# Scaling the attention result instead of the probabilities: 1/sum spread, turned and multiplied into P times V

## The chip, the cores and the metric

The kernel runs on one core of a Trainium2 chip. A core has a matrix engine (TensorE, PE in the rows; its weight loads are PEld), VectorE (DVE), ScalarE (ACT), GpSimd (POOL) and SyncE (SP), which run their own instruction streams and meet at semaphores. The metric is the device time in microseconds (us) of one execution; lower is better.

## What is computed

A macaron block in float32 over x of shape 16 x 256 x 128: a feed-forward layer with top-1 routing over 8 experts, then self-attention, then the feed-forward layer again. The change touches the attention alone:

```python
q, k = rope(q), rope(k)                       # 16 heads of 64, T = 256
attn = softmax(einsum('bhqd,bhkd->bhqk', q, k) / 8, axis=-1)
out  = einsum('bhqk,bhkd->bhqd', attn, v)     # 16 batches
out  = out.transpose(0, 2, 1, 3).reshape(B, T, H * hd) @ Wo
```

## The kernel before

All code is written engine by engine, and the order of an engine's instructions is the order in which its function issues them; nothing is rearranged later. Attention goes batch by batch (16), a batch has two halves, and a half has four slots (`s` = 0 to 3). A slot `g` = 4 * half + s stands for one pair of heads (`x` = 0, 1); so a batch has 8 slots and the kernel 128. Batches 1 to 4 and 5 to 14 are loops, the first and the last are written out. Between batches 4 and 5 the statistics of the remaining rows are finished; batches 1 to 4 also carry `dve_rest`, four small VectorE operations (lines 616 and 1101) in each of the slots 6 and 7.

The pair of slot g travels through three slots:

- In slot g TensorE computes the scores (line 805), VectorE the negated row maximum (L1072), ScalarE the exponential with its row sums into `E` and `total` (L980), and VectorE the reciprocal (L1078). VectorE then multiplies `E` of head 0 by it (L1082) and GpSimd `E` of head 1 (L1188).
- In slot g + 1 TensorE turns both scaled `E` (`pe_turn_e`, L814, four 128 x 128 transposes for each head), with one other piece of work between the two heads, since both go through the same PSUM bank; ScalarE copies each out to `ET` (L973; the buffer of odd pairs lies in `w_raw`).
- In slot g + 2 TensorE multiplies by V into the first 256 columns of PSUM bank 5 (`pe_pv`, L827), and ScalarE copies that to `OT`, which lies in `shared` (L968). Each `pe_pv` waits until the `OT` copy of the pair before it is done (`ot_set`).

Around these, TensorE has projections of q, k and v (L786, three passes each, over high and low parts), transposes of the rotated q and k (L794), of the normalised x (L780), and the output product with `Wo` (L833, in slot 2). VectorE has the two rope products of a projected tile (L1055 `rot_u`, L1058 `rot_w`), which GpSimd adds (L1181), and copies of q and k (L1065). The order on VectorE in a slot is: maximum; rope 1, rope 3 or the q/k copies; reciprocal and scaling of `E`; rope 0 or rope 2, or the small work. In slot 6 TensorE waits for rope 3 before its second projection:

```python
            elif s == 2 and half == 1 and prep:
                pe.wait_ge(rope_w, 4 * tau + 4)
                pe_project(pe, 0, 5, 7)
```

and after it comes `pe_pv` of slot 4's pair. In slot 0 the projection behind `pe_pv` waits for a q/k copy of VectorE (`qk_set`).

Of the kernel before, what the change touches and what calls it, by code (L numbers as in the profile page):

```python
# [22 lines left out]
ALU = mybir.AluOpType  # L23
# [62 lines left out]
def macaron_kernel(nc, x, wq, wk, wv, wo, wr, br, w1, b1, w2, b2, consts, out):  # L86
# [9 lines left out]
    with ExitStack() as ctx:  # L96
# [60 lines left out]
        total = sb("total", [P, 2, 2, QT])  # L157
        recip = sb("recip", [P, 2, 2, QT])
        E = sb("E", [P, 2, 2, QT, SEQ])
# [94 lines left out]
        recip_set = sem("recip_set")  # L254
        dve_prob_set = sem("dve_prob_set")
        pool_prob_set = sem("pool_prob_set")
        et_mm = sem("et_mm")
# [502 lines left out]

        T_BANK, PV_BANK, LAST_WO_BANK = 4, 5, 7
        NP = HEADS // 2
        REST_AT = 1 + PT // 4
# [45 lines left out]
        def pe_turn_e(pe, b, g, x):  # L809
            pe.wait_ge((dve_prob_set, pool_prob_set)[x], NP * b + g + 1)  # L810
            wait(pe, et_set, HEADS * b + 2 * g + x)
            for kt in range(QT):
                for t in range(QT):
                    mm = pe.transpose(bank[T_BANK][:, kt * SEQ + t * P:kt * SEQ + (t + 1) * P],  # L814
                                      E[:, g % 2, x, t, kt * P:(kt + 1) * P], ident)
            mm.then_inc(et_mm, 1)

        def pe_pv(pe, b, g):
            half, j = g // PAIRS, g % PAIRS
            pe.wait_ge(et_set, HEADS * b + 2 * g + 2)  # L820
            if j == 0:
                pe.wait_ge(v_set, 4 * b + 2 * half + 2)
            wait(pe, ot_set, NP * b + g)
            for kt in range(QT):
                for x in range(2):
                    i = 2 * j + x
                    mm = pe.matmul(bank[PV_BANK][HEAD * x:HEAD * x + HEAD, 0:SEQ], V[:, half, kt, i * HEAD:(i + 1) * HEAD],  # L827
                                   ET[g % 2][:, x, kt * SEQ:(kt + 1) * SEQ], start=(kt == 0), stop=(kt == QT - 1))
# [135 lines left out]
        def act_ot(act, b, g):  # L964
            act.wait_ge(pv_mm, NP * b + g + 1)
            if g == 0:
                wait(act, wo_mm, QT * b)
            act.activation(OT[:, g, :], bank[PV_BANK][:, 0:SEQ], ACT.Copy).then_inc(ot_set, 1)  # L968

# [105 lines left out]
        def dve_recip(dve, b, g):  # L1075
            p = g % 2
            dve.wait_ge(exp_set, NP * b + g + 1)
            dve.reciprocal(recip[:, p, :, :].rearrange("p x t -> p (x t)"),  # L1078
                           total[:, p, :, :].rearrange("p x t -> p (x t)")).then_inc(recip_set, 1)
            dve.wait_ge(recip_set, NP * b + g + 1)  # L1080
            for t in range(QT):
                ins = dve.tensor_scalar(E[:, p, 0, t, :], E[:, p, 0, t, :], recip[:, p, 0, t:t + 1], None, ALU.mult)  # L1082
            ins.then_inc(dve_prob_set, 1)

# [19 lines left out]
        def dve_slot(dve, b, half, s, first, last, rest):  # L1104
# [25 lines left out]
            elif s == 3 and half == 0:  # L1130
                if not first:
                    dve_measure(dve, b - 1)
                if not last:
                    dve_x_lo(dve, b + 1)
            if rest and half == 1 and s >= 2:
                dve_rest(dve, b, 2 * (s - 2))
# [15 lines left out]
        def attention_vector(dve):  # L1152
# [14 lines left out]
            with dve.Fori(REST_AT, BATCH - 1) as b:  # L1167
                dve_batch(dve, b)
            dve_batch(dve, BATCH - 1, last=True)
            dve.wait_ge(ffn[1].measured, TILES - QT)  # L1170
            route(dve, ffn[1], 1, 0)
# [11 lines left out]

        def pool_prob(pool, b, g):
            p = g % 2
            pool.wait_ge(recip_set, NP * b + g + 1)
            for t in range(QT):
                ins = pool.tensor_scalar(E[:, p, 1, t, :], E[:, p, 1, t, :], recip[:, p, 1, t:t + 1], None, ALU.mult)  # L1188
            ins.then_inc(pool_prob_set, 1)

        def pool_batch(pool, b, first=False, last=False):
            for half in range(2):
                for s in range(PAIRS):
# [3 lines left out]
                    if not (first and g < 1):  # L1197
                        pool_prob(pool, *behind(b, g, 1))
                    if first:
# [6 lines left out]
        def attention_gpsimd(pool):  # L1206
# [5 lines left out]
            for b in range(1, BATCH):  # L1212
                pool_batch(pool, b, last=b == BATCH - 1)
            pool_prob(pool, BATCH - 1, NP - 1)

# [106 lines left out]
```

## Time and profile before

| | us |
|---|---|
| median of 3 executions | 1105.23 (1103.8 to 1111.07) |
| the profiled execution's own time | 1110.59 |
| its span | 1108.8 |
| TensorE / VectorE / ScalarE / GpSimd busy in the span | 969.4 / 851.2 / 561.0 / 554.2 |
| granted TensorE clock, mean | 0.948 of full |

The attention stage runs from about 173 to 945 us of the span. Busy times of TensorE are of overlapping, pipelined records; the start of one group to the start of the next is what a group takes from the engine's time, while the mean length of a record includes its latency.

### The profile page before, as it was taken

The numbers are of one execution on the slowest core, as the hardware profiler recorded it, in microseconds if no ns is written. First come the engines' busy times: TensorE is split into PE (matmuls) and PEld (weight loads), VectorE is DVE, ScalarE is ACT, GpSimd is POOL, SyncE is SP. The second block draws the span as 40 slices with busy tenths as digits, with TensorE's granted clock in tenths as the row PEclk, the third lists the DMA queues.
The fourth block names the chain that finished last, engine by engine and source line by source line (L and its number), as shares of the span: only waits on it lengthen the run. The fifth ranks groups of instructions, "written<-read, shape, count | busy, mean of one in ns | idle before, by whom it ended". The sixth has DMA issues, their size and how long they took to land.

```text
span 1108.8 us, 23871 instructions
## 1 busy us (share of the span) xinstructions
PE 969.4 (87%) x6449; PEld 711.3 (64%) x6450; DVE 851.2 (77%) x2176; ACT 561.0 (51%) x1719; POOL 554.2 (50%) x526
## 2 busy tenths in 40 slices
PE   3479997789999998999999999999999996679984
PEld 3469985566666665665666666666666564669873
DVE  7557797888888987788877888878878873567775
ACT  1223333566666665666566566565656664223321
POOL 0571414875555654546555565555655551460372
PEclk9679998999999998999999999999999996679997
DMA  9832321000000000000000000000000000032224
GB/s 232 254 94 63 89 56 22 20 11 1 0 0 0 1 0 0 1 0 0 0 0 0 0 0 0 0 0 0 0 0 0 0 1 1 29 84 66 67 77 136
DMA packets 52966, 36.16 MB, mean 33 GB/s; under 512 B 8736, under 2 KB 47680, under 8 KB 52928
## 3 DMA queue, kind: packets, MB, share of 16 engines
q1 hardware_dynamic: 48576, 26.80, 9.5%
q0 software_dynamic: 4352, 8.94, 2.6%
q8 instruction: 13, 0.21, 0.1%
q14 instruction: 25, 0.20, 0.1%
HBM read 19.95 MB, written 15.77 MB: 32 GB/s over the span
## 4 chain that ended last, share of the span: by engine, by line
PE 60%; DVE 15%; ACT 9%; issue 9%; POOL 5%; DMA 2%; DVEq 1%; ACTq 0%; SPq 0%; POOLq 0%
PE bank L814 10%; PE bank L827 9%; PE bank L786 8%; PE bank L805 8%; PE bank L368 5%; PE bank L833 5%; PE bank L347 5%; ACT E L980 4%; PE bank L357 3%; PE bank L794 3%; ACT ET L973 2%; DVE negmax L1072 2%; DVE rot_u L1055 2%; DVE E L1082 2%; DVE rot_w L1058 2%
## 5 line engine op out<-in xcount | busy, mean ns | idle before, releaser
L1188 POOL TENSOR_SCALAR E<-E,recip 128x256 f32<-128x256 f32 x256 | 248.3, 979 | 242.1 <-DVE recip L1078 242.1
L980 ACT ACTIVATE E<-bank,negmax 128x256 f32<-128x256 f32 x512 | 234.7, 477 | 11.7 <-DVE negmax L1072 10.0
L1181 POOL TENSOR_TENSOR w_raw<-rot_u,rot_w 128x512 f32<-128x512 f32 x128 | 163.4, 1279 | 115.5 <-DVE rot_w L1058 113.0
L814 PE MATMUL bank<-con,E 128*128 128x128 f32 x1024 | 168.7, 288 | 36.0 <-ACT w_raw L973 15.1
L1072 DVE TENSOR_REDUCE negmax<-bank 128x2 f32<-128x512 f32 x256 | 164.0, 681 | 34.1 <-PE bank L805 32.0
L814 PEld LDWEIGHTS bank<-con,E 128*128 128x128 f32 x1024 | 109.8, 142 | 113.5 <-issue 36.7
L1082 DVE TENSOR_SCALAR E<-E,recip 128x256 f32<-128x256 f32 x256 | 150.0, 627 | 4.5
L805 PE MATMUL bank<-qk 64*128 64x256 f32 x1024 | 145.2, 402 | 0.3 <-DVE qk L1065 0.3
L639 DVE TENSOR_SCALAR shared<-bank,b_col 128x128 f32<-128x128 f32 x384 | 108.2, 344 | 38.1 <-PE bank L357 33.9
L973 ACT ACTIVATE w_raw<-bank 128x512 f32<-128x512 f32 x128 | 77.5, 605 | 113.5 <-PE bank L814 113.5
L973 ACT ACTIVATE ET<-bank 128x512 f32<-128x512 f32 x128 | 77.7, 607 | 107.8 <-PE bank L814 107.8
L465 ACT ACTIVATE shared<-bank 128x512 f32<-128x512 f32 x96 | 57.3, 597 | 132.8 <-PE bank L347 131.4
L805 PEld LDWEIGHTS bank<-qk 64*128 64x128 f32 x1024 | 88.2, 186 | 50.5 <-issue 37.7
L1065 DVE COPY qk<-bank 128x512 f32<-128x512 f32 x128 | 87.4, 687 | 33.6 <-PE bank L794 33.6
L368 PE MATMUL bank<-W,shared 128*128 x768 | 102.7, 277 | 6.7 <-DVE shared L639 6.3
L786 PE MATMUL bank<-w_hi,xT_hi 128*128 128x512 f32 x192 | 94.1, 490 | 16.6 <-DVE rot_w L1058 14.4
L980 ACT ACTIVATION_READ_ACCUMULATOR E<-bank,negmax 128x1 f32 x512 | 108.1, 211 | 0.0
L723 POOL DMA_INDIRECT grouped_x<-XN,place x64 | 64.4, 1007 | 83.3 <-DVE place L599 64.7
L368 PEld LDWEIGHTS bank<-W,shared 128*128 128x128 f32 x768 | 93.3, 192 | 9.3 <-issue 9.2
L1055 DVE TENSOR_TENSOR rot_u<-bank,con 128x512 f32<-128x512 f32 x128 | 87.1, 681 | 11.5 <-PE bank L786 11.3
L752 POOL DMA_INDIRECT XN<-grouped_y,place x48 | 46.4, 966 | 88.5 <-DMA grouped_y<-Y 75.6
L1058 DVE TENSOR_TENSOR rot_w<-bank,con 128x512 f32<-128x512 f32 x128 | 86.6, 677 | 0.0
(112 smaller groups left out, 1571.8 us busy)
## 6 DMA issues: line engine op xcount, KB each, us to landing
grouped_y<-Y SPq DMA_DIRECT2D x72, 64.0 KB, 1.6
XG<-grouped_x SPq DMA_DIRECT2D x48, 64.5 KB
XG<-grouped_x SPq DMA_DIRECT2D x48, 64.0 KB
X<-in_x SPq DMA_DIRECT2D x4, 512.0 KB, 6.9
out<-X SPq DMA_DIRECT2D x8, 256.0 KB, 4.3
grouped_x<-blank SPq DMA_DIRECT2D x1, 1548.0 KB, 20.3
grouped_x<-blank SPq DMA_DIRECT2D x1, 1536.0 KB, 8.9
E<-in_w SPq DMA_DIRECT2D x1, 1024.0 KB, 16.9
```

What stands on the lines that cost most here:

```text
L368: mm = pe.matmul(bank[5 + p][:, 0:D], HT[:, p, c, :], W2[:, bass.ds(e2 * (FC * D) + c * D, D)], start=(c == 0), stop=(c == FC - 1))
L786: mm = pe.matmul(bank[at][:, :], xs[:, t * P:(t + 1) * P], ws[:, 2 * kind + half, :], start=(a == 0), stop=(a == 2))
L805: mm = pe.matmul(bank[2 * p + x][:, t * SEQ:(t + 1) * SEQ], qk[rows, half, j, 0, t * P:(t + 1) * P], qk[rows, half, j, 1, :], start=True, ...
L814: mm = pe.transpose(bank[T_BANK][:, kt * SEQ + t * P:kt * SEQ + (t + 1) * P], E[:, g % 2, x, t, kt * P:(kt + 1) * P], ident)
L973: act.activation(ET[g % 2][:, x, :], bank[T_BANK][:, :], ACT.Copy).then_inc(et_set, 1)
L980: ins = act.activation(E[:, p, x, t, :], bank[2 * p + x][:, t * SEQ:(t + 1) * SEQ], ACT.Exp, bias=negmax[:, p, x, t:t + 1], accum_out=tota ...
L1055: dve.tensor_tensor(rot_u[:, pb, :].rearrange("p (h d) -> p h d", d=HEAD), src.rearrange("p (h d) -> p h d", d=HEAD), table(kind, 0, t).un ...
L1058: dve.tensor_tensor(rot_w[:, pb, :].rearrange("p (h j d) -> p h j d", j=2, h=HALF)[:, :, ::-1, :], src.rearrange("p (h j d) -> p h j d", j ...
L1072: dve.tensor_reduce(negmax[:, p, x, :], bank[2 * p + x][:, :].rearrange("p (t s) -> p t s", t=QT), AX.X, ALU.max, negate=True).then_inc(ma ...
L1082: ins = dve.tensor_scalar(E[:, p, 0, t, :], E[:, p, 0, t, :], recip[:, p, 0, t:t + 1], None, ALU.mult)
L1181: pool.tensor_tensor(rot[:, m // QT, m % QT, :], rot_u[:, m % 2, :], rot_w[:, m % 2, :], ALU.add).then_inc(rot_set, 1)
L1188: ins = pool.tensor_scalar(E[:, p, 1, t, :], E[:, p, 1, t, :], recip[:, p, 1, t:t + 1], None, ALU.mult)
```

## The change

`E` stays unscaled. The reciprocals (2 row tiles x 2 heads, 4 numbers in each partition) are written by VectorE with the row tile outermost; GpSimd spreads each over 64 columns in one copy (`pool_spread`), into a 128 x 256 stretch of the buffer `XG`, which the attention doesn't use otherwise; TensorE turns that by two 128 x 128 transposes into columns 256 to 511 of PSUM bank 5, just ahead of the product with V; and when ScalarE has copied the product to `OT` (now signalled by `ot_out`), VectorE multiplies `OT` in place by the turned reciprocals (`dve_ot`) and gives `ot_set`. `dve_ot` of slot g - 2 stands at the end of VectorE's slot g, ahead of `dve_rest`. Two scalings of 128 x 256 on VectorE and two on GpSimd leave each slot. `pe_turn_e` waits for the exponential alone.

```diff
-        recip = sb("recip", [P, 2, 2, QT])
+        recip = sb("recip", [P, 2, QT, 2])
...
+        spread = tuple(XG[:, :, :].rearrange("p r d -> p (r d)")[:, k * SEQ:(k + 1) * SEQ] for k in range(2))
...
         def pe_turn_e(pe, b, g, x):
-            pe.wait_ge((dve_prob_set, pool_prob_set)[x], NP * b + g + 1)
+            pe.wait_ge(exp_set, NP * b + g + 1)
...
+            pe.wait_ge(spread_set, NP * b + g + 1)
             wait(pe, ot_set, NP * b + g)
+            for t in range(QT):
+                pe.transpose(bank[PV_BANK][:, SEQ + t * P:SEQ + (t + 1) * P], spread[g % 2][:, t * P:(t + 1) * P], ident)
             for kt in range(QT):
...
-            act.activation(OT[:, g, :], bank[PV_BANK][:, 0:SEQ], ACT.Copy).then_inc(ot_set, 1)
+            act.activation(OT[:, g, :], bank[PV_BANK][:, 0:SEQ], ACT.Copy).then_inc(ot_out, 1)
...
-            dve.reciprocal(recip[:, p, :, :].rearrange("p x t -> p (x t)"),
-                           total[:, p, :, :].rearrange("p x t -> p (x t)")).then_inc(recip_set, 1)
-            dve.wait_ge(recip_set, NP * b + g + 1)
-            for t in range(QT):
-                ins = dve.tensor_scalar(E[:, p, 0, t, :], E[:, p, 0, t, :], recip[:, p, 0, t:t + 1], None, ALU.mult)
-            ins.then_inc(dve_prob_set, 1)
+            wait(dve, spread_set, NP * b + g - 1)
+            dve.reciprocal(recip[:, p, :, :].rearrange("p t x -> p x t"), total[:, p, :, :]).then_inc(recip_set, 1)
+
+        def dve_ot(dve, b, g):
+            dve.wait_ge(ot_out, NP * b + g + 1)
+            dve.tensor_tensor(OT[:, g, :], bank[PV_BANK][:, SEQ:2 * SEQ], OT[:, g, :], ALU.mult).then_inc(ot_set, 1)
...
+            if not (first and g < 2):
+                dve_ot(dve, *behind(b, g, 2))
             if rest and half == 1 and s >= 2:
...
-        def pool_prob(pool, b, g):
-            p = g % 2
+        def pool_spread(pool, b, g):
             pool.wait_ge(recip_set, NP * b + g + 1)
-            for t in range(QT):
-                ins = pool.tensor_scalar(E[:, p, 1, t, :], E[:, p, 1, t, :], recip[:, p, 1, t:t + 1], None, ALU.mult)
-            ins.then_inc(pool_prob_set, 1)
+            wait(pool, pv_mm, NP * b + g - 1)
+            pool.tensor_copy(spread[g % 2].rearrange("p (t x d) -> p t x d", t=QT, x=2),
+                             recip[:, g % 2, :, :].unsqueeze(3).to_broadcast([P, QT, 2, HEAD])).then_inc(spread_set, 1)
```

In the last batch `dve_ot` of slots 4 and 5 stands ahead of that batch's extra VectorE work (the statistics and normalisation for the second feed-forward layer), and that of the last two pairs behind the batch.

Where the instructions move, on TensorE: slot 6 of the loop over batches 5 to 14, from the transposes of head 1 to the next scores. The REGISTER_ALU lines work out semaphore values. Before:

```order
L814 MATMUL bank<-con,E 128x128 x4
L886 REGISTER_ALU
L786 MATMUL bank<-w_hi,xT_hi 128x512
L786 MATMUL bank<-w_lo,xT_hi 128x512
L786 MATMUL bank<-w_hi,xT_lo 128x512
L822 REGISTER_ALU
L827 MATMUL bank<-ET,V 64x256 x4
L800 REGISTER_ALU
L805 MATMUL bank<-qk 128x256 x4
```

The same place in the changed kernel (its line numbers are shifted; `XG` is the spread reciprocals):

```order
L815 MATMUL bank<-con,E 128x128 x4
L890 REGISTER_ALU
L787 MATMUL bank<-w_hi,xT_hi 128x512
L787 MATMUL bank<-w_lo,xT_hi 128x512
L787 MATMUL bank<-w_hi,xT_lo 128x512
L823 REGISTER_ALU
L827 MATMUL bank<-con,XG 128x128 x2
L831 MATMUL bank<-ET,V 64x256 x4
L801 REGISTER_ALU
L806 MATMUL bank<-qk 128x256 x4
```

Two transposes have come in ahead of the product with V, and nothing has left.

On VectorE, the same loop, from the reciprocal of slot 5 to rope 3 of slot 6. Before:

```order
L1078 RECIPROCAL recip<-total 128x4
L1082 TENSOR_SCALAR E<-E,recip 128x256 x2
L1052 REGISTER_ALU
L768 REGISTER_ALU
L1055 TENSOR_TENSOR rot_u<-bank,con 128x512
L1058 TENSOR_TENSOR rot_w<-bank,con 128x8x2x32
L1070 REGISTER_ALU
L1072 TENSOR_REDUCE negmax<-bank 128x2 x2
```

After (`shared` is `OT`):

```order
L1083 RECIPROCAL recip<-total 128x2x2
L1056 REGISTER_ALU
L769 REGISTER_ALU
L1059 TENSOR_TENSOR rot_u<-bank,con 128x512
L1062 TENSOR_TENSOR rot_w<-bank,con 128x8x2x32
L1087 TENSOR_TENSOR shared<-bank,shared 128x256
L1074 REGISTER_ALU
L1076 TENSOR_REDUCE negmax<-bank 128x2 x2
```

The scaling of `E` ahead of rope 2 is gone, and the product on `OT` stands between rope 2 and the next maximum.

On VectorE, slot 6 of the loop over batches 1 to 4, which has the rest work. Before:

```order
L1078 RECIPROCAL recip<-total 128x4
L1082 TENSOR_SCALAR E<-E,recip 128x256 x2
L616 ISA x2
L616 SCALAR_TENSOR_TENSOR X<-XN,half_gate,X 128x128
L1100 REGISTER_ALU
L1101 ISA
L1101 BN_STATS stats<-X 128x6
```

After:

```order
L1083 RECIPROCAL recip<-total 128x2x2
L1087 TENSOR_TENSOR shared<-bank,shared 128x256
L616 ISA x2
L616 SCALAR_TENSOR_TENSOR X<-XN,half_gate,X 128x128
L1104 REGISTER_ALU
L1105 ISA
L1105 BN_STATS stats<-X 128x6
```

The scaling, which waited for nothing but the reciprocal, has given its place to the product, which waits for ScalarE's copy.

## Rows read from the trace of the kernel before

**Rows 1.** Busy time by engine over the whole span.

```profile
PE 969.4 (87%) x6449; PEld 711.3 (64%) x6450; DVE 851.2 (77%) x2176; ACT 561.0 (51%) x1719; POOL 554.2 (50%) x526
```

**Rows 2.** Stretches: length; busy us (count) of PE, PEld, DVE, ACT, POOL; clock; DMA.

```profile
606.42:652.05 45.63, 43.49 (x297) 29.36 (x295) 37.10 (x72) 28.35 (x94) 25.57 (x24) 1.00 0.00 0
...
233.03:417.55 184.52, 175.04 (x1178) 117.48 (x1176) 157.28 (x313) 114.77 (x373) 102.30 (x97) 1.00 0.00 1
...
184.26:233.03 48.77, 38.68 (x238) 24.96 (x239) 41.53 (x67) 26.74 (x89) 39.00 (x37) 0.97 0.08 21
```

**Rows 3.** Waits of TensorE from 425 to 885 us: total, times, longest.

```profile
PE bank L786 <- DVE rot_w L1058: 8.5, 10, 0.9
PE bank L814 <- ACT w_raw L973: 5.9, 20, 0.3
PE bank L814 <- ACT ET L973: 5.0, 20, 0.3
```

**Rows 4.** Groups by line and shape: busy, mean ns of one, idle before.

```profile
L1188 POOL TENSOR_SCALAR E<-E,recip 128x256 f32<-128x256 f32 x256 | 248.3, 979 | 242.1 <-DVE recip L1078 242.1
L814 PE MATMUL bank<-con,E 128*128 128x128 f32 x1024 | 168.7, 288 | 36.0 <-ACT w_raw L973 15.1 <-ACT ET L973 9.2 <-DVE E L1082 8.4
...
L1047 DVE TENSOR_TENSOR xT_lo<-bank,xT_hi 128x256 fp32r<-128x256 f32 x16 | 6.8, 424 | 22.8 <-ACT xT_hi L962 22.8
```

**Rows 5.** Chain that ended last, 605 us: four transposes, product with V, scores.

```profile
605.04 0.44 PE bank L794 x4
605.48 1.01 PE bank L827 x8
606.49 1.06 PE bank L805 x8
```

**Rows 6.** Timeline of TensorE, 630 us: the two transposes of x, then scores.

```profile
630.31 0.38 PE L780 MATMUL bank<-con,xn 128*128 128x128 f32 x2
630.62 0.49 PE L805 MATMUL bank<-qk 64*128 64x256 f32 x2
```

**Rows 7.** Timeline of slots 5 and 6 of a batch, 594 to 601 us.

```profile
594.96 1.46 DVE L1082 TENSOR_SCALAR E<-E,recip 128x256 f32<-128x256 f32 x2
596.94 0.67 DVE L1058 TENSOR_TENSOR rot_w<-bank,con 128x512 f32<-128x512 f32 x1
597.54 1.27 DVE L1072 TENSOR_REDUCE negmax<-bank 128x2 f32<-128x512 f32 x2
...
597.21 0.66 PE L814 MATMUL bank<-con,E 128*128 128x128 f32 x4
...
600.06 0.50 PE L786 MATMUL bank<-w_hi,xT_hi 128*128 128x512 f32 x1 [0.85 <-DVE rot_w L1058]
```

**Rows 8.** Timeline of the first batch, 196 to 204 us.

```profile
196.32 0.66 PE L814 MATMUL bank<-con,E 128*128 128x128 f32 x4 [1.47 <-DVE E L1082]
...
200.27 3.06 DVE L1082 TENSOR_SCALAR E<-E,recip 128x256 f32<-128x256 f32 x2
...
203.39 0.66 PE L814 MATMUL bank<-con,E 128*128 128x128 f32 x4 [2.92 <-DVE E L1082]
```

**Rows 9.** Timeline of slots 6, 7 and 0 around batches 2 and 3.

```profile
320.73 0.34 DVE L616 SCALAR_TENSOR_TENSOR X<-XN,half_gate,X  x1
320.89 0.38 ACT L968 ACTIVATE shared<-bank 128x256 f32<-128x256 f32 x1 [0.31 <-PE bank L827]
...
325.19 0.84 DVE L1082 TENSOR_SCALAR E<-E,recip 128x256 f32<-128x256 f32 x2
...
327.67 1.29 DVE L1072 TENSOR_REDUCE negmax<-bank 128x2 f32<-128x512 f32 x2 [0.19 <-issue]
...
329.75 0.50 PE L786 MATMUL bank<-w_hi,xT_hi 128*128 128x512 f32 x1
```

**Rows 10.** Timeline of the last batch, 922 to 925 us.

```profile
922.48 0.66 PE L814 MATMUL bank<-con,E 128*128 128x128 f32 x4 [2.89 <-DVE E L1082]
...
924.61 1.98 PE L827 MATMUL bank<-w_raw,V 128*64 128x256 f32 x8
```

More of the change, by code:

```diff
@@ L254, in macaron_kernel @@
         recip_set = sem("recip_set")
-        dve_prob_set = sem("dve_prob_set")
-        pool_prob_set = sem("pool_prob_set")
+        spread_set = sem("spread_set")
+        ot_out = sem("ot_out")
         et_mm = sem("et_mm")
@@ L1169, in attention_vector @@
             dve_batch(dve, BATCH - 1, last=True)
+            dve_ot(dve, BATCH - 1, NP - 2)
+            dve_ot(dve, BATCH - 1, NP - 1)
             dve.wait_ge(ffn[1].measured, TILES - QT)
@@ L1197, in pool_batch @@
                     if not (first and g < 1):
-                        pool_prob(pool, *behind(b, g, 1))
+                        pool_spread(pool, *behind(b, g, 1))
                     if first:
@@ L1213, in attention_gpsimd @@
                 pool_batch(pool, b, last=b == BATCH - 1)
-            pool_prob(pool, BATCH - 1, NP - 1)
+            pool_spread(pool, BATCH - 1, NP - 1)
         def blank_rows(sp, k):
```

## The prediction

> **What bounds the kernel now.** I read the busy times first, then stretches of the attention stage, then what TensorE waits for, then single instructions. TensorE is busy 87% of the span, VectorE 77%, the other two half of it [rows 1]. Over the whole span that says little, so the reader should take one steady batch: of its 45.63 us TensorE is busy 43.49 at full clock, and VectorE 37.10 [rows 2]. TensorE idles 45.63 - 43.49 = 2.14 us in a batch. The waits of TensorE in ten steady batches say where [rows 3]: 8.5 us in ten waits for VectorE's second rope product, 0.85 a batch, and 10.9 us in forty waits for ScalarE's copy of a turned `E`, 1.09 a batch. Neither the scaling of `E` on VectorE nor that on GpSimd appears in that list. So the kernel is bound by TensorE in the 14 middle batches, and what the change relieves there is not what TensorE waits for, with one exception below. The first batch is another case: 38.68 us busy in 48.77 [rows 2].
>
> A number for the whole is made against the profiled execution's own time, 1110.6 us, and the difference is then put on the median of 1105.2, which is 0.5% lower.
>
> **Added on TensorE: two transposes in each of 128 slots.** Four transposes of this shape, with work queued behind them, take 0.44 us of the chain before the product with V begins, 0.11 each [rows 5]. That is exactly the place of the new ones: behind four transposes or a projection, ahead of the product. Two cost 0.22, and 128 x 0.22 = **28.2 us**. What could hide them? The waits that are left in a batch start from work of the same slot: the copy of `ET` from the transposes of head 0 just before, rope 3 from the scores just before. The product with V stands behind both, so work added there is not absorbed by them. From above, the transposes of x, followed by the scores, which have another tile shape, take 0.31 for two [rows 6]; that would be 39.7 us in all. From below a transpose would be free only in a gap ahead of the product, and no row shows one. I take 0.22, since its row has the same neighbours, and keep 0.31 for the range.
>
> A transpose record is 288 ns long on the mean [rows 4], but that is its latency: at 0.44 for four the records overlap. The Trainium skill, "TensorE: Matmul & The Clock Gate", Part 4 (PE-mode transpose), gives about 275 ns for a transpose in a kernel, most of it access latency. The row agrees on the length and not on the pace. If each added one held TensorE for its whole 0.288, the addition would be 128 x 2 x 0.288 = 73.7 instead of 28.2; this is one of the rivals.
>
> **Removed from VectorE, and put on it.** Two scalings leave a slot: 0.84 us for the pair at the shortest [rows 9], 1.46 in slot 5 [rows 7], up to 3.06 in the first batch [rows 8]. One product of 128 x 256 with one operand in PSUM comes in; the nearest row of that shape is 0.42 [rows 4]. The reciprocal stays. So VectorE has 0.4 to 1.0 us more room in a slot. Where is that worth something? At the wait for rope 3. In slot 6 the scores end about where the next transposes begin, 597.21 [rows 7]; the maximum starts 0.33 later, because rope 2 was still running, pushed by the 1.46 us of scaling before it. From there the maximum and rope 3 run back to back, and TensorE goes on at 600.06, after a wait of 0.85. Without the scaling rope 2 ends 1.4 us sooner; the new product then fits in (0.42; ScalarE's `OT` copy, 0.38 long [rows 9], follows on the product with V, well before), and the maximum starts right behind the scores. The chain scores, maximum, rope 3 keeps its length, so only 0.33 of the 0.85 goes: 14 x 0.33 = **-4.6 us**. If all of the 0.85 went, it would be -11.9.
>
> The Trainium skill, "SBUF - State Buffer", section "SBUF: two separate sides", says that VectorE and GpSimd have a shared port pair that one of them holds for a whole instruction while the other waits, and that this concerns VectorE operations in a two-port mode or with two SBUF inputs. The rows behave like it: the same pair of scalings took 0.84, 1.46 and 3.06. The new product has one SBUF input, so by the rule it stays at 0.42; if it queued as the scaling did, 0.62 more would come to the four late places below, 2.5 us.
>
> In the first batch GpSimd also issues gathers, the scalings stretch to 3 us, and TensorE waits 1.47 and 2.92 us for them [rows 8], among others. With the transposes of `E` free from the exponential on, the idle time there should fall to that of a steady batch: (48.77 - 38.68) - 2.14 = 8.0, so **-8.0 us**, with 5 and 9 as bounds, since the q/k transposes still need GpSimd's sums, which stand behind those gathers.
>
> **A new wait on VectorE.** `dve_ot` waits for ScalarE's copy of the product with V, and behind it on VectorE stand the rest work and the next maximum; the exponentials and the q/k copies wait for these. In most slots this costs nothing: the `OT` copy of 0.38 [rows 9] and the product of 0.42 follow the product with V, about 0.9 with their hand-overs, and the scores that the next maximum needs take 1.06 in the same time [rows 5]. In slots 6 and 7 of batches 1 to 4 there are 1.3 us of rest work behind it. There it began at 320.73; now it follows `OT` (320.89 + 0.38) and the product (0.42), 321.75, 1.0 later [rows 9]. The lateness passes through the maximum and the exponentials of slot 7 to the reciprocal, the rest work and the maximum of slot 0 (327.67) and the q/k copy behind it, for which the projection at 329.75 waits. TensorE comes there 0.22 later anyway: 4 x (1.0 - 0.22) = **+3.1 us**. The same lateness meets the statistics between batches 4 and 5, where TensorE waits for the whole chain: **+0.8**. In the last batch two products ahead of statistics and normalisation, which bound that batch, cost 0.3 to 0.5, and three pairs of transposes fall where the product takes 1.98 instead of 1.01 us, at the lower clock [rows 5, 10], 0.22 more for each pair: **+1.2**. The wait of 2.89 there ends 0.6 sooner, but the next step that bounds TensorE is behind the normalisation, so I give it nothing.
>
> **GpSimd.** One copy of 128 x 256 for two scalings of 0.98 [rows 4]. It has half its time free and its result is needed two slots later; nothing is expected. The new wait of `pool_spread` for the product with V ends about when its reciprocal is ready. Its cover is that distance of over 4 us.
>
> **Sum.** 28.2 - 4.6 - 8.0 + 3.1 + 0.8 + 1.2 = **+20.7 us**: 1110.6 becomes 1131.3, and the median 1105.2 becomes **1126**, 1.9% slower. A steady batch becomes 45.63 + 8 x 0.22 - 0.33 = 47.06.
>
> **The rivals.** *The waits absorb the transposes (faster).* If VectorE's lateness, and not the length of the chains, made the remaining waits, the whole idle time of a batch would be there to fill: 8 x 0.22 - 2.14 = -0.38, in 14 batches -5.3, in the first -8.0 + 6 x 0.22 = -6.7, in the last, which idles most, nothing: -12.0, which makes 1093, 1.1% faster. For it speaks that VectorE is 81% busy and gets lighter; against it that each wait starts from work of its own slot. It decides for faster only if over 1.76 of the 2.14 us is filled. *The relief is larger (no change).* The wait for rope 3 goes whole (-7.3 more) and the rest work costs nothing (-3.9): 1126 - 11.2 = 1115, at 0.9%. *Latency in series (slower still).* 73.7 instead of 28.2: 1171. *Late everywhere.* If `dve_ot` held the next maximum in every slot, and that reached TensorE with the 0.42 of the product, 120 x 0.42 = 50 more, 1176; against it stands the 0.9 beside 1.06 above. *The change doesn't do what it says*, in that GpSimd's spread holds up the sums behind it: it would have to be longer than the 1.96 us that it replaces.
>
> **How the numbers follow.** The forecast 0.81; larger relief 0.08; absorbed 0.05; series 0.03; late everywhere 0.03. The range: the larger relief gives 1115, with 1 more in the first batch 1114; at 0.31 a pair the forecast is 1137, and with the 2.5 of the port and 3 less relief in the first batch 1142. So 1114 to 1142. A measurement of this kernel can tell about 1% from no change, that is 1094 to 1116. Faster by over 1%: 0.05. Within 1%: 0.08 and 0.03 of the forecast's own lower end, 0.11. Slower: 0.84.
>
> **What the changed profile would show.** The two transposes as a group of 256, with 0.22 us from their start to that of the product; a steady batch of 47.1 us with TensorE busy over 96% of it; the wait for rope 3 at about 0.5; no wait of TensorE for the spread or for `OT`; the first batch at 42 us (48.77 - 8.0 + 1.3); 0.8 us more wait at slot 0 of batches 1 to 4; VectorE's product at 0.42 in all 128. I am wrong if the pair of transposes takes far from 0.22, or if the maximum is late in slots where I gave it room.

## Result and profile after

| | before | after |
|---|---|---|
| median, us | 1106.58 (4 runs, 1103.8 to 1111.07) | 1124.59 (4 runs, 1123.84 to 1124.74) |
| ratio | | 1.0157, 95% interval 1.0121 to 1.0194 |
| the profiled execution's own time, and its span | 1110.59, 1108.8 | 1124.7, 1122.9 |

The changed kernel is 1.6% slower; the forecast was 1126 us. The trace of before that the forecast was worked out from is of one of the longer executions, so the two traces lie 14.1 us apart and the medians 18.0. In all, 49 executions of the kernel before took 1103.0 to 1112.7 us. One place that can make such a spread, the last batch, is measured below, in the experiment that leaves the product out.

The page after, busy time by engine, answers to [rows 1]: VectorE lost 96.6 us of work and GpSimd 198.1, and TensorE, which had the most, got 23.8 more.

```profile
PE 993.2 (88%) x6705; PEld 739.9 (66%) x6706; DVE 754.6 (67%) x2048; ACT 569.1 (51%) x1719; POOL 356.1 (32%) x398
```

The groups that are new, by line and shape: the spread on GpSimd, the transposes of it, the product on `OT`.

```profile
L1087 DVE TENSOR_TENSOR shared<-bank,shared 128x256 f32<-128x256 f32 x128 | 53.5, 418 | 71.5 <-ACT shared L972 71.5
L1195 POOL COPY XG<-recip 128x256 f32<-128x256 f32 x128 | 51.1, 399 | 368.4 <-PE bank L831 312.1 <-DVE recip L1083 56.2
L827 PE MATMUL bank<-con,XG 128*128 128x128 f32 x256 | 49.6, 276 | 0.0
```

Each scores product of TensorE (`L806` now) marks the start of a slot, and that of slot 0 the start of a batch. Measured from start to start, the stretches of [rows 2] now read: the first batch, one steady batch, batches 1 to 4, and of these batches 2 to 4 alone.

```profile
183.46:225.41 41.95, 38.31 (x251) 25.23 (x251) 30.53 (x57) 26.72 (x89) 27.01 (x30) 1.00 0.09 26
609.70:656.80 47.10, 45.14 (x313) 31.19 (x311) 31.47 (x63) 29.03 (x94) 13.30 (x16) 1.00 0.00 0
225.41:414.90 189.49, 180.75 (x1243) 124.73 (x1241) 132.68 (x279) 115.41 (x370) 53.15 (x64) 1.00 0.00 0
272.51:414.90 142.39, 135.61 (x933) 93.56 (x931) 100.52 (x214) 87.07 (x280) 39.86 (x48) 1.00 0.00 0
```

That gives a table of the span by place, which is the best way to hold a sum of terms against a trace:

| place | before | after | measured | forecast |
|---|---|---|---|---|
| first batch | 48.77 | 41.95 | -6.8 | -6.7 |
| batches 1 to 4 | 184.52 | 189.49 | +5.0 | +8.8 |
| batch 5, with the stall ahead of its second slot | 52.00 | 53.56 | +1.6 | +2.2 |
| batches 6 to 14 | 410.63 | 423.72 | +13.1 | +12.9 |
| last batch, to the step behind its statistics | 68.31 | 70.54 | +2.2 | +3.4 |
| outside of these | 344.6 | 343.6 | -0.9 | 0 |
| sum (span) | 1108.8 | 1122.9 | +14.1 | +20.6 |

The forecast's column is its own terms, placed: 0.22 for a pair of transposes (6 pairs fall into the first batch, 10 into the last), and 0.33 off for each rope wait. The last batch is measured up to the first transpose of `R` (L408), for which TensorE waits 2.28 us in both kernels.

The waits of TensorE in ten steady batches (440 to 900 us), the view of [rows 3]: total, times, longest. The wait for rope 3 fell from 0.85 to 0.66 a batch, the two for `ET` are what they were.

```profile
PE bank L787 <- DVE rot_w L1062: 6.6, 10, 0.7
PE bank L815 <- ACT w_raw L977: 5.9, 20, 0.3
PE bank L815 <- ACT ET L977: 5.0, 20, 0.3
```

The timeline of slot 6 with what leads to it shows both main terms at once. It answers to [rows 7].

```profile
590.70 0.60 PE L795 MATMUL bank<-con,w_raw 128*128 128x128 f32 x4
591.13 0.38 PE L827 MATMUL bank<-con,XG 128*128 128x128 f32 x2
591.44 1.08 PE L831 MATMUL bank<-ET,V 128*64 128x256 f32 x8
...
598.39 0.39 ACT L972 ACTIVATE shared<-bank 128x256 f32<-128x256 f32 x1 [0.16 <-PE bank L831]
598.58 0.68 DVE L1062 TENSOR_TENSOR rot_w<-bank,con 128x512 f32<-128x512 f32 x1
599.18 0.41 DVE L1087 TENSOR_TENSOR shared<-bank,shared 128x256 f32<-128x256 f32 x1
599.18 1.13 PE L806 MATMUL bank<-qk 64*128 64x256 f32 x8
600.25 0.66 PE L815 MATMUL bank<-con,E 128*128 128x128 f32 x4
600.37 1.29 DVE L1076 TENSOR_REDUCE negmax<-bank 128x2 f32<-128x512 f32 x2 [0.78 <-PE bank L806]
602.90 0.50 PE L787 MATMUL bank<-w_hi,xT_hi 128*128 128x512 f32 x1 [0.65 <-DVE rot_w L1062]
```

The added pair runs from 591.13 to 591.44, 0.31 from its start to that of the product with V, where the prediction said 0.22 would be seen. But the product starts late behind a projection too: in the trace of before it began 0.33 after the start of the last projection pass, and here the transposes begin 0.23 after that pass (596.72 to 596.95). 0.23 + 0.31 - 0.33 is 0.21. So 0.31 is what the pair shows and about 0.22 is what it adds. Further down, the product on `OT` (599.18) is over at 599.59 and the maximum starts at 600.37, 0.12 behind the next transposes; VectorE waited 0.78 for the scores. In before the distance was 0.33 [rows 7]. So 0.21 of the 0.85 could be recovered there, not 0.33: the prediction had let the maximum start right with the transposes.

### The profile page after: what moved, and what is told of

Read it like the earlier page. It is cut to its first block, busy times and chain, and to the rows that moved or that the text cites. A ratio compares the mean times of both kernels' runs of the same rounds, so it can differ in the third digit from the quotient of the medians.

```text
span 1122.9 us, 24424 instructions
## 1 busy us (share of the span) xinstructions
PE 993.2 (88%) x6705; PEld 739.9 (66%) x6706; DVE 754.6 (67%) x2048; ACT 569.1 (51%) x1719; POOL 356.1 (32%) x398
## 4 chain that ended last, share of the span: by engine, by line
PE 70%; DVE 10%; issue 6%; ACT 6%; POOL 4%; DMA 2%; DVEq 1%; ACTq 0%; SPq 0%; POOLq 0%
PE bank L787 12%; PE bank L815 12%; PE bank L831 11%; PE bank L806 10%; PE bank L368 5%; PE bank L837 5%; PE bank L347 5%; PE bank L357 3%; ACT ET L977 2%; PE bank L827 2%; PE bank L795 2%; ACT w_raw L977 2%; DVE negmax L1076 2%; POOL grouped_x L723 1%; PE bank L415 1%
## 5 line engine op out<-in xcount | busy, mean ns | idle before, releaser
L1195 POOL COPY XG<-recip 128x256 f32<-128x256 f32 x128 | 51.1, 399 | 368.4 <-PE bank L831 312.1
L806 PE MATMUL bank<-qk 64*128 64x256 f32 x1024 | 145.2, 402 | 0.3 <-DVE qk L1069 0.3
L806 PEld LDWEIGHTS bank<-qk 64*128 64x128 f32 x1024 | 88.1, 186 | 50.6 <-issue 42.1
L1087 DVE TENSOR_TENSOR shared<-bank,shared 128x256 f32<-128x256 f32 x128 | 53.5, 418 | 71.5 <-ACT shared L972 71.5
L972 ACT ACTIVATE shared<-bank 128x256 f32<-128x256 f32 x128 | 49.5, 387 | 61.1 <-PE bank L831 55.6
```

The source lines that it names most:

```text
L806: mm = pe.matmul(bank[2 * p + x][:, t * SEQ:(t + 1) * SEQ], qk[rows, half, j, 0, t * P:(t + 1) * P], qk[rows, half, j, 1, :], start=True, ...
```

## Experiments

Batch lengths are from the scores of one batch to those of the next, in the profiled execution; "batch 10" stands for the steady ones, which agree within 0.05. Ratios are to the kernel before, run on the same chip; the experiments ran on several chips, on which the median of the kernel before lay between 1107.0 and 1111.2, so medians in us of different experiments are compared with care.

**Transposes alone.** The kernel before with two more transposes ahead of the product with V, of a constant into columns that nothing reads. All scalings stay.

```diff
+            for t in range(QT):
+                pe.transpose(bank[PV_BANK][:, SEQ + t * P:SEQ + (t + 1) * P], con[:, t * P:(t + 1) * P], ident)
```

> The kernel before with two transposes of the identity (columns 0 to 255 of the constants) into columns 256 to 511 of PSUM bank 5 ahead of each product with V; nobody reads them and nothing else is changed. My theory (the transposes come on TensorE's own path): 0.21 us for each of the 128 pairs, 26 to 27 us, 1.024 of the kernel before, and a steady batch of 47.3 us (45.63 + 1.65). Waits absorb them: under 10 us and a steady batch under 46.2. Latency in series: 70 us or more.

1128.62 us, ratio 1.0187 (1.0148 to 1.0225). Batch 10 takes 47.09, which is +1.46 and not 8 x 0.22 = 1.76. The wait for rope 3 fell here too, to the same 0.66, with VectorE's scaling still in place:

```profile
PE bank L786 <- DVE rot_w L1060: 6.6, 10, 0.7
```

Transposes ahead of slot 6's scores give the late maximum time to catch up: it starts 0.12 behind the next transposes (608.37 and 608.25), as in the changed kernel, and not 0.33. The 0.3 that I had counted as the gain of a lighter VectorE is therefore reached by the transposes alone, and steady batches cost the same with the relief (47.08) as without it.

**Relief alone.** The changed kernel without the transposes; only the first pair's are left. The product on `OT` then multiplies by old numbers.

```diff
             for t in range(QT):
-                pe.transpose(bank[PV_BANK][:, SEQ + t * P:SEQ + (t + 1) * P], spread[g % 2][:, t * P:(t + 1) * P], ident)
+                if isinstance(b, int) and b == 0 and g == 0:
+                    pe.transpose(bank[PV_BANK][:, SEQ + t * P:SEQ + (t + 1) * P], spread[g % 2][:, t * P:(t + 1) * P], ident)
```

> The changed kernel with the transposes of the reciprocals for the first pair alone; VectorE multiplies by what they left in PSUM, so the attention result is not rightly normalised. What is left is the relief of the change. My theory: 1124.6 - 127 x 0.21 = 1098, 0.992 of the kernel before, of which 8 us lie in the first batch (about 40.8 us there instead of 48.77) and 0.2 in a steady batch (45.4). The product on the attention result and its wait cost TensorE something too: over 1103.

1099.28 us, ratio 0.9924 (0.9896 to 0.9951). First batch and batch 10:

```profile
183.88:224.72 40.84, 37.19 (x240) 24.01 (x240) 30.54 (x57) 26.31 (x88) 26.99 (x30) 1.00 0.10 27
596.65:641.96 45.31, 43.36 (x296) 29.30 (x294) 31.46 (x63) 28.54 (x94) 13.32 (x16) 1.00 0.00 0
```

Alone the relief gives 0.31 in a steady batch (my 0.33) and 7.9 in the first (my 8.0). From here to the changed kernel is 47.08 - 45.31 = 1.77, which is 8 x 0.22. The pair has its full price once the lateness is gone. The wait for rope 3 is 0.65 here too.

**Transposes doubled.** Four instead of two, the same two written twice.

```diff
-            for t in range(QT):
+            for t in (0, 1, 0, 1):
```

> The changed kernel with each pair of transposes issued twice, into the same place. My theory: again 26 to 27 us over the changed kernel, 1151, 1.040 of the kernel before, steady batch 48.7. If there were room ahead of the product with V that the first pair has used only in part, the second pair would cost less or more than the first in the run that adds them to the kernel before.

1150.26 us, ratio 1.0393 (1.0353 to 1.0433). Batch 10:

```profile
624.31:673.10 48.79, 46.84 (x329) 32.92 (x327) 31.47 (x63) 29.01 (x93) 13.29 (x16) 1.00 0.00 0
```

48.80 - 47.08 = 1.72, or 0.215 for a pair, while TensorE's records of them are 276 ns long. The whole moved by 25.7 us for 128 pairs, 0.20 each. Latency in series (0.58 a pair) falls by this run, and so does the rival that the remaining waits absorb transposes: the first two found 0.3 of lateness to fill, the next two nothing.

**The product left out.** The changed kernel without `dve_ot`; the attention result stays unscaled.

```diff
-            act.activation(OT[:, g, :], bank[PV_BANK][:, 0:SEQ], ACT.Copy).then_inc(ot_out, 1)
+            act.activation(OT[:, g, :], bank[PV_BANK][:, 0:SEQ], ACT.Copy).then_inc(ot_set, 1)
...
-            if not (first and g < 2):
-                dve_ot(dve, *behind(b, g, 2))
...
-            dve_ot(dve, BATCH - 1, NP - 2)
-            dve_ot(dve, BATCH - 1, NP - 1)
```

> The changed kernel without VectorE's product on the attention result and its wait (ScalarE's copy gives the signal), so the attention result is not normalised. My theory of the batches 1 to 4: there the product delays the rest work and the q/k copies, so that these batches fall from 47.5 to 47.1 us or a little less, and the others keep 47.08: 1 to 3 us in all, 1122. Late everywhere: the steady batches fall by 0.5 us or more, 8 us and more in all.

1119.64 us, ratio 1.0117 (1.007 to 1.0163). Batch 10 is 47.08 with it and without it, so nothing is late in every slot. What it costs is in batches 2 to 4 (47.46 against 47.08) and at the stall between batches 4 and 5, where TensorE waits for the statistics. That stall lies in slot 0 of batch 5. The changed kernel, and without the product:

```profile
414.90:427.02 12.12, 7.23 (x40) 4.79 (x38) 7.28 (x38) 7.34 (x19) 0.80 (x2) 0.72 0.00 1
413.87:425.04 11.17, 7.97 (x40) 5.15 (x38) 6.39 (x35) 6.65 (x16) 0.80 (x2) 0.71 0.00 1
```

TensorE's idle time in the slot (length less busy) falls from 4.89 to 3.20, so the product costs 1.7 us of waiting there. The length of the slot shows less of it, because the same instructions were busy for 7.23 us in one trace and 7.97 in the other.

The last batch takes 65.54 us without the product and 70.54 with it. No cause in the code can be read from this 5.0, since the last batch moves by as much where its code is the same. Two kernels of the experiments below have the same code there: the kernel before with rope 3 moved, and the fastest one, with the change in the first batch alone, rope 3 moved and no offset. It takes 63.76 us in one trace and 68.25 in the other, with a granted clock of 0.89 and 0.81:

```profile
875.94:939.70 63.76, 51.64 (x341) 35.55 (x339) 37.17 (x105) 35.91 (x105) 22.86 (x22) 0.89 0.00 1
866.29:934.54 68.25, 54.97 (x340) 38.68 (x338) 37.16 (x105) 35.87 (x105) 22.87 (x22) 0.81 0.00 1
```

For the kernel before there is one trace (68.31 us, 0.82), so that its own spread comes from here is likely and not shown.

**The product behind the rest work.** In slots 6 and 7 `dve_ot` and `dve_rest` change places.

```diff
-            if not (first and g < 2):
-                dve_ot(dve, *behind(b, g, 2))
             if rest and half == 1 and s >= 2:
...
+            if not (first and g < 2):
+                dve_ot(dve, *behind(b, g, 2))
```

> The changed kernel with `dve_ot` behind the rest work in slots 6 and 7 of batches 1 to 4, where it stood ahead of it. Theory A (the product's wait there holds the rest work, the next maximum and the q/k copies): batches 2 to 4 go from 47.46 to 47.09, the 0.37 that leaving the product out gave, and the stall between batches 4 and 5 gets 0.4 to 0.8 shorter; 1.1 + 0.6 = 1.7 us, the whole at 1123. Theory B (the cost is VectorE's work, wherever it stands): no change, 1124.6. Theory C: `dve_ot` comes later and TensorE waits for it ahead of the next product with V; batches 2 to 4 grow beyond 47.5.

1120.88 us, ratio 1.0104 (1.0067 to 1.0142). The order is what costs: batches 2 to 4 take 47.07, as with no product at all, and the stall's batch 51.58 instead of 53.56, 2.0 shorter where I expected 0.4 to 0.8. Slot 0 of batch 5 in this run:

```profile
413.61:423.74 10.13, 6.73 (x39) 4.69 (x37) 6.63 (x36) 6.67 (x17) 0.80 (x2) 0.83 0.00 1
```

TensorE idles 3.40 us here, so 1.5 of the 2.0 is waiting (4.89 less 3.40) and 0.5 is busy time at another granted clock (0.83, where it was 0.72). The clock can do as much by itself: the kernel before, and the kernel with the change in its first batch alone, have the same VectorE work there and idle 4.25 and 4.19, but the slot takes 11.79 and 10.84.

```profile
417.55:429.34 11.79, 7.54 (x37) 4.72 (x35) 8.27 (x39) 6.78 (x17) 3.96 (x4) 0.71 0.00 1
411.11:421.95 10.84, 6.65 (x37) 4.37 (x36) 8.22 (x39) 6.78 (x17) 3.59 (x4) 0.84 0.00 1
```

The changed kernel in slots 7 and 0 of such a batch, VectorE's product, the rest's first operation, the maximum, and TensorE's projection:

```profile
321.09 0.42 DVE L1087 TENSOR_TENSOR shared<-bank,shared 128x256 f32<-128x256 f32 x1 [0.58 <-ACT shared L972]
321.43 0.34 DVE L616 SCALAR_TENSOR_TENSOR X<-XN,half_gate,X  x1
...
323.17 1.29 DVE L1076 TENSOR_REDUCE negmax<-bank 128x2 f32<-128x512 f32 x2 [0.21 <-issue]
...
325.11 0.50 PE L787 MATMUL bank<-w_hi,xT_hi 128*128 128x512 f32 x1 [0.29 <-DVE qk L1069]
```

And with the two in the other order:

```profile
319.27 0.35 DVE L616 SCALAR_TENSOR_TENSOR X<-XN,half_gate,X  x1
...
320.73 0.41 DVE L1087 TENSOR_TENSOR shared<-bank,shared 128x256 f32<-128x256 f32 x1
321.06 1.29 DVE L1076 TENSOR_REDUCE negmax<-bank 128x2 f32<-128x512 f32 x2
```

VectorE's 0.58 of waiting is gone, since the rest work runs in that time, and so is TensorE's wait. By place, the changed kernel lost 1.15 us in batches 2 to 4 and 1.5 at the stall by this order of two calls, 2.6 in all; the medians differ by 3.7.

**Rope 3 right behind rope 2.** In both kernels VectorE takes rope 3 of slots 2 and 6 ahead of that slot's maximum, directly behind rope 2.

```diff
-            elif s == 2 and prep:
-                dve_rope(dve, tau, 3)
...
+                dve_rope(dve, tau, 3)
```

> The changed kernel with VectorE's rope 3 moved from behind the maximum of slots 2 and 6 to directly behind rope 2 of the slot before. The changed kernel still waits 0.65 us for rope 3 once in a batch. My theory: with the scaling gone VectorE idles 0.8 us ahead of the maximum of slot 6, the maximum comes 0.5 late, and since nothing stands between the exponential and its transposes now, that costs nothing: 0.65 x 14 = 9 us less, 1115, steady batch 46.45. If the late maximum becomes the wait instead, the steady batch stays within 0.2 of 47.08.

> The same move of rope 3 in the kernel before. There the wait is 0.85 us. If only the order of VectorE mattered: 0.85 x 14 = 12 us less, 1095. My theory: the maximum of slot 6 then starts 1.3 us late, and exponential and scaling of slot 6 with it, which had about 1 us of room before their transposes, so that 0.3 to 0.8 of the 0.85 comes back as a wait for the scaled probabilities: steady batch 45.1 to 45.6, 1100 to 1107.

The changed kernel becomes 1118.65 us, ratio 1.0092 (1.0062 to 1.0122), batch 10 46.60; the kernel before becomes 1102.97, ratio 0.9951 (0.9927 to 0.9975), batch 10 45.02. The wait for rope 3 is gone in both, and in each another wait takes part of its place. In the changed kernel slot 6 is 0.93 shorter and slot 2 0.44 longer (7.38 against 6.94 us), where the output product now waits. Waits of TensorE in the steady batches from 440 us on, the changed kernel:

```profile
PE bank L837 <- DVE shared L1087: 2.0, 9, 0.2
```

and the kernel before:

```profile
PE bank L814 <- DVE E L1082: 6.1, 10, 0.6
```

In the kernel before it is the maximum of slot 6 that comes late now, 1.53 behind the start of the slot's transposes where it was 0.33, and with it the exponential and the scaling of `E` that slot 7's transposes need (0.61 a batch):

```profile
642.05 0.66 PE L814 MATMUL bank<-con,E 128*128 128x128 f32 x4
643.58 1.28 DVE L1072 TENSOR_REDUCE negmax<-bank 128x2 f32<-128x512 f32 x2
647.43 0.65 PE L814 MATMUL bank<-con,E 128*128 128x128 f32 x4 [0.59 <-DVE E L1082]
```

The edit still gives 0.61 net in a steady batch. In batches 2 to 4, which carry the rest work, it costs 0.2 instead, in both kernels (46.34 against 46.18 in the kernel before, 47.65 against 47.46 in the changed one).

**The change in the first batch alone.** The first six pairs of the first batch are treated as in the changed kernel, all others as before.

```diff
+        def late(b, g):
+            return isinstance(b, int) and b == 0 and g < LATE
...
-            pe.wait_ge((dve_prob_set, pool_prob_set)[x], NP * b + g + 1)
+            if late(b, g):
+                pe.wait_ge(exp_set, NP * b + g + 1)
+            else:
+                pe.wait_ge((dve_prob_set, pool_prob_set)[x], NP * b + g + 1 - LATE)
```

> The kernel before with the change in the first six pairs of the first batch alone (unscaled, spread, turned, product on the attention result), all others scaled as before. My theory (8 us of waits are relieved in the first batch, six pairs of transposes cost 1.3 there, and nothing else of the change is worth its cost): first batch 42 to 42.5 us instead of 48.77, all other batches as before, 1100.5, 0.994. If the relief came from the later batches too, less than half of it is seen.

> The two before together: the change in the first six pairs alone, and rope 3 moved. They touch different batches, so the differences should add: 1100.5 plus what the move is worth in the kernel before, 1094 to 1100.

Alone: 1105.26 us, ratio 0.9958 (0.9941 to 0.9976), where I expected 0.994. On this chip, where the kernel before took 1109.4, that is about 2 us more than expected. The first batch is 41.93 as planned, but each later one 45.80 instead of 45.63, by a wait that the kernel before doesn't have:

```profile
PE bank L826 <- DVE xT_lo L1064: 3.2, 10, 0.3
```

With rope 3 moved: 1099.09 us, ratio 0.9906 (0.9876 to 0.9936), and the same 0.16 on top of each batch (45.18 against 45.02).

**The same without the offset.** In slot 4 the instruction that waits for `xT_lo` was no longer the transpose but the calculation of the shifted value, which then ran behind the wait. The first scaled pair counts 7 instead, and the value is the old one.

```diff
+        def step(b, g):
+            return LATE + 1 if isinstance(b, int) and b == 0 and g == LATE else 1
...
-                pe.wait_ge((dve_prob_set, pool_prob_set)[x], NP * b + g + 1 - LATE)
+                pe.wait_ge((dve_prob_set, pool_prob_set)[x], NP * b + g + 1)
...
-            ins.then_inc(dve_prob_set, 1)
+            ins.then_inc(dve_prob_set, step(b, g))
```

> The change in the first six pairs of the first batch alone, with rope 3 moved forward everywhere, as in the run first_batch_rope, but written without the offset of 6 in the values that TensorE waits for ahead of the transposes of `E`: the first scaled pair of each engine counts 7 on its semaphore. Theory A: the 0.17 us by which each later batch was longer in first_batch (45.80 instead of 45.63) is the calculation of that value, which stands behind the wait for `xT_lo` in slot 4. Then steady batches are 45.02 here (those of before_rope), 14 batches are 2.2 us shorter, and the whole is 1099.1 - 2.2 = 1097. Theory B: the 0.17 comes from something else that the first batch's code brings, then steady batches stay at 45.18 and the whole at 1099.

1093.65 us, ratio 0.9864 (0.9835 to 0.9892): 1.4% faster than the kernel before, and the fastest kernel of this study that computes the whole block. The calculation of the value was the cause of the 0.17: steady batches take 45.02. That is worth about 2 us. The median, on another chip, fell by 5.4, and 1097 was expected; the profiled execution took 1096.4, and four of the six 1093.3 to 1093.7, a difference that the change of a value doesn't explain. The first batch takes 41.24. Batch 10:

```profile
596.17:641.17 45.00, 43.09 (x296) 29.28 (x295) 36.13 (x72) 28.46 (x94) 25.71 (x24) 1.00 0.00 0
```

**One scaling alone left out.** The kernel before without GpSimd's scaling (head 1 isn't normalised), and without VectorE's (head 0 isn't); TensorE waits for the exponential in its place.

```diff
-            pe.wait_ge((dve_prob_set, pool_prob_set)[x], NP * b + g + 1)
+            pe.wait_ge((dve_prob_set, exp_set)[x], NP * b + g + 1)
...
-                        pool_prob(pool, *behind(b, g, 1))
+                        pass
```

> The kernel before with the scaling of `E` on GpSimd left out (head 1 isn't normalised), VectorE's scaling kept. In steady batches: VectorE's pair of scalings is no longer beside GpSimd's, if it then takes 0.84 everywhere, rope 2 of slot 6 is early and the wait for rope 3 gives back what the whole relief gave, 0.31 (45.31 against 45.62). In the first batch: if GpSimd's work, and its scalings standing between the gathers, was what held TensorE, nearly all of the 8 us goes: 41 to 43. If VectorE's own scaling held it, 45 or more stay.

> The kernel before with the scaling of `E` on VectorE left out (head 0 isn't normalised), GpSimd's kept. Steady batches: 45.31, as with the whole relief, since rope 2 of slot 6 is early in any case. First batch: what is left then is what GpSimd's scaling behind its gathers costs; if VectorE's scaling (the two waits of 1.47 and 2.92 that name it) was the cause, 8 - 4.4 = 3.6 us stay and the batch takes 44.4; if GpSimd's is, it stays near 48.

Without GpSimd's: 1096.58 us, ratio 0.9886 (0.9841 to 0.993); without VectorE's: 1093.05, ratio 0.9854 (0.9809 to 0.9898). Steady batches are 45.31 in both, as with the whole relief. The first batch is 42.24 and 45.60, so taking away GpSimd's scaling alone brings 6.5 of its relief of 7.9, and taking away VectorE's alone 3.2; the two overlap. The waits of the kernel before [rows 8] name VectorE's scaling, and yet that is the smaller part. TensorE's waits for a scaled `E` in the first batch, in before, without GpSimd's scaling, and without VectorE's:

```profile
PE bank L814 <- DVE E L1082: 5.0, 4, 2.9
PE bank L814 <- DVE E L1082: 1.1, 1, 1.1
PE bank L814 <- POOL E L1184: 4.4, 3, 2.3
```

Without VectorE's scaling TensorE waits for GpSimd's instead, 4.4 us in three waits. Without GpSimd's, VectorE's own comes sooner, for the reason that the timeline shows. In before:

```profile
199.93 2.49 POOL L1181 TENSOR_TENSOR w_raw<-rot_u,rot_w 128x512 f32<-128x512 f32 x2
...
202.39 2.23 POOL L1188 TENSOR_SCALAR E<-E,recip 128x256 f32<-128x256 f32 x2
```

and without GpSimd's scaling:

```profile
198.50 1.27 POOL L1181 TENSOR_TENSOR w_raw<-rot_u,rot_w 128x512 f32<-128x512 f32 x1 [0.48 <-DVE rot_w L1058]
198.84 1.39 DVE L1082 TENSOR_SCALAR E<-E,recip 128x256 f32<-128x256 f32 x2
...
203.65 0.62 DVE L1082 TENSOR_SCALAR E<-E,recip 128x256 f32<-128x256 f32 x2
```

In before GpSimd is behind, so its two rope sums run back to back just when VectorE scales (200.27 for 3.06, over at 203.33, 0.91 after the sums' end at 202.42). With GpSimd on time only one sum is running then (198.50 to 199.77), and VectorE's pair ends 0.46 after it.

## Why the prediction came out right, and where its steps were off

*TensorE bounds the steady batches, and a pair of transposes costs 0.22.* Right: 0.22 by leaving them out, 0.215 by doubling them, and a steady batch of 47.08 where 47.06 was forecast. What I said the profile would show, 0.22 from the transposes' start to the product's, was wrong: it is 0.31, with 0.09 of that there before. TensorE is busy 95.8% of the batch (45.14 of 47.10), not over 96%.

*The sum, and some luck.* The terms add up to +20.7. The traces lie 14.1 apart, so by place the sum was 6.6 too large: 3.8 in batches 1 to 4, 1.2 in the last batch, 0.6 at the stall, and 0.9 outside. The medians lie 18.0 apart, because the trace of before is of a long execution. That 1126 stands so near to 1124.6 is in part luck of that kind.

*The relief of rope 3, 0.33 a batch.* The net of a steady batch is right, the step behind it was off. The wait went from 0.85 to 0.65, not to 0.52; another 0.12 came from slot 2, which I had not named (6.84 us in before, 6.72 without the transposes). 0.20 + 0.12 is the 0.31 of the relief alone. And the term isn't a gain of the lighter VectorE in this kernel: with the transposes in place, 47.09 with the scalings and 47.08 without them, it is worth nothing in a steady batch, because the transposes already take away the same lateness. The wait stays at 0.65 in the changed kernel, without its transposes, and with them doubled, so what is left is the chain of scores, maximum and rope 3 itself.

*The first batch, 8.0 of relief.* Right in size (7.9, in which the granted clock rose from 0.97 to 1.00). Its cause was named too roughly: GpSimd's load shifts its sums under VectorE's scaling.

*Batches 1 to 4, +3.1.* This is the term that was mis-sized most: it came out at about -0.8. These batches were 2.0 over four steady ones before (184.52 against 4 x 45.63) and are 1.2 over them now (189.49 against 4 x 47.08). Three steps failed.

First, the lateness at slot 0. With no pair, one pair and two pairs of transposes, slot 0 of batch 3 reads:

```profile
316.19:322.42 6.23, 5.17 (x37) 3.37 (x35) 4.58 (x11) 3.91 (x15) 0.40 (x1) 1.00 0.00 0
320.00:326.02 6.02, 5.39 (x40) 3.59 (x38) 4.36 (x11) 3.70 (x14) 0.40 (x1) 1.00 0.00 0
325.13:330.99 5.86, 5.52 (x41) 3.80 (x39) 4.28 (x11) 3.54 (x13) 0.40 (x1) 1.00 0.00 0
```

A steady slot 0 takes 5.42, 5.65 and 5.88 in the same kernels, so TensorE loses 0.8, 0.4 and nothing. The lateness that reaches it is thus 0.8 and not the 1.0 that was worked out, and one pair in each slot takes 0.4 off it, not 0.22. That fits the two pairs on the way, those of slots 7 and 0 (2 x 0.22), where the prediction took off one.

Second, the number of places. The first batch has no rest work, and slot 0 of batch 1 takes 5.65, as in a steady batch; three batches pay, not four, and the fourth place is the slot with the stall.

Third, slot 2 of batches 2 to 4 in before took 7.39 us against 6.84 in a steady one (7.18 in batch 1), a wait of its own that I hadn't looked for, and which is gone after (6.94 in both). Transposes alone remove it as well: batches 2 to 4 take 47.1 there, as steady ones do.

*The stall, +0.8.* The batch grew by 1.6, of which 1.4 is its steady growth. TensorE's wait there tells more, since it leaves the clock out: 4.25 before, 4.89 after, +0.6. Two larger parts stand behind it. The product in its place costs 1.7 (4.89 against 3.20 without it), and the scaling of `E` that it replaced had cost 0.8 (4.25, against 3.42 in the run without VectorE's scaling).

*The last batch, +1.2 beside its transposes.* 2.2 measured against 3.4 in all. The same code took 63.76 and 68.25 us there in two traces, so a difference of this size shows nothing, and the term stays untested.

*The port.* The forecast weighed whether the new product would queue behind GpSimd's work as the scaling did. It didn't: the 128 took 409 to 426 ns, and 91 of them had work of GpSimd beside them. The Trainium skill, "SBUF — State Buffer", section "SBUF: two separate sides", states that the shared port pair concerns VectorE operations in a two-port mode or with two SBUF inputs, and the product has one of its two in PSUM. The trace agrees with it.

*The rivals.* Series, late everywhere, and absorbed transposes are excluded by the runs above. The larger relief did not come (the wait for rope 3 keeps 0.65). Its second half, that the rest work costs nothing, is wrong as a mechanism: the order of product and rest work costs 1.15 us in batches 2 to 4. On balance it looks right, because slot 2 gave back more.

## To carry to other kernels

Take the engine that bounds each stage and price what is added to it by its pace in a row with the same neighbours, not by record length. When a saving and an addition both act on the same wait, don't add them: try each alone in thought, and ask what the addition does to the lateness that the saving was to remove. A change that pays in one stage and costs in another can be made in that stage alone, and its bookkeeping must not put an instruction behind a critical wait. Before a difference between two traces is put down to the code, compare the granted clock of that stretch in both: the idle time of the bounding engine is the safer figure.

## What the runs showed of the hardware

- A pair of VectorE scalings of 128 x 256 takes 0.62 us alone and 0.84 beside GpSimd's scaling. A pair that meets one of GpSimd's sums of two SBUF operands takes 1.00 to 1.41 in the run without GpSimd's scaling and 1.25 to 1.59 in the kernel before, and 3.06 where two sums ran back to back; it ends 0.4 to 0.9 after the sum does. GpSimd's own scaling is 0.93 us in the run without VectorE's and 0.98 with it, so it is VectorE that pays.
- GpSimd spreads 4 columns over 128 x 256 in 0.40 us, where its scaling of the same shape takes 0.98.
- One register calculation of TensorE that stands behind a wait instead of ahead of it costs 0.16 to 0.17 us each time: xT_lo was ready 0.06 before the weight load in the kernel before, 0.22 before it in the run with the offset.
- The same code of TensorE's last batch took 63.76 us at a granted clock of 0.89 and 68.25 at 0.81, and the slot with the stall 10.84 at 0.84 and 11.79 at 0.71, with idle times of 4.19 and 4.25.
